# The read-out products of a state-space stage, two units per GpSimd instruction

### What does this kernel compute?

```python
dA = jnp.exp(dt[..., None] * A)
dBu = dt[..., None] * Bs[:, :, None, :] * xi[..., None]
def step(h, inp):
    a, bu, c = inp
    h = a * h + bu
    y = jnp.einsum('bdn,bn->bd', h, c)
    return (h, y)
_, ys = lax.scan(step, h0, (dA_t, dBu_t, C_t))
y = jnp.moveaxis(ys, 0, 1) + xi * D_ssm
y = y * jax.nn.silu(z)
return y @ out_proj_w.T + out_proj_b
```

### What does the change do?

GpSimd makes the read-out products of two neighbouring units in one instruction, with 2 x 396 columns. Both units belong to the same group of four, so they take the same row of `crep`, which is broadcast over the pair. The instruction waits until both scans are done, stands one unit later in GpSimd's program, and raises the semaphore of the finished products by 2.

```diff
--- before.py
+++ after.py
@@ -1279,11 +1279,12 @@
 
                 def output(g):
                     k, w = g // NU, g % NU
-                    pool.wait_ge(scanned, g + 1)
+                    pool.wait_ge(scanned, g + 2)
                     pool.wait_ge(c_got[k % 2], 64 * (k // 2 + 1))
                     after(pool, y_mm, g // 4 + 1 - HCB // 4)
-                    pool.tensor_tensor(hc[:, g % HCB, :], hst[:, g % HSB, :], crep[:, k % 2, w // 4, :],
-                                       ALU.mult).then_inc(hc_done, 1)
+                    pool.tensor_tensor(hc[:, g % HCB:g % HCB + 2, :], hst[:, g % HSB:g % HSB + 2, :],
+                                       crep[:, k % 2, w // 4, :].unsqueeze(1).to_broadcast([P, 2, CH]),
+                                       ALU.mult).then_inc(hc_done, 2)
 
                 def low_part(j):
                     pool.wait_ge(dt_back, j + 1)
@@ -1315,8 +1316,8 @@
 
                 for t in range(-4 * NU, ALL + NU):
                     k, w = t // NU, t % NU
-                    if 0 <= t - 1 < ALL:
-                        output(t - 1)
+                    if t % 2 == 0 and 0 <= t - 2 < ALL:
+                        output(t - 2)
                     if 0 <= k + 2 < NK:
                         if w == 1:
                             low_part(k + 2)
```

### Where does the old version spend its time?

How to read it: one execution, slowest core, us unless ns; L and a number is a source line. 1 busy time by engine, 2 the same in 40 slices (tenths; PEclk the granted TensorE clock), 3 DMA queues, 4 the chain that set the end, 5 groups by cost and what they waited for, 6 DMA issues and landing times. The chain is left out here.

```text
span 2334.6 us, 37453 instructions
## 1 busy us (share of the span) xinstructions
PE 1891.3 (81%) x11004; PEld 777.2 (33%) x11004; DVE 1615.1 (69%) x2337; ACT 1429.1 (61%) x2678; POOL 1168.6 (50%) x1170
## 2 busy tenths in 40 slices
PE   8687887897887887896777777777776697899997
PEld 3354454432454454332222222222221132333333
DVE  5589888634789887434899999999999736311112
ACT  5565665666665665676667666666666376655553
POOL 0276665402666665004998999889998502000000
PEclk9799999898998998996666666666665699899997
DMA  2000000000000000005546455554645000000002
GB/s 65 3 2 5 2 3 3 2 1 2 1 5 2 2 3 1 1 0 117 129 107 132 114 120 123 118 126 106 139 108 131 27 0 0 1 1 1 1 1 56
DMA packets 58373, 102.86 MB, mean 44 GB/s; under 512 B 18496, under 2 KB 36992, under 8 KB 58112
## 3 DMA queue, kind: packets, MB, share of 16 engines
q1 hardware_dynamic: 58240, 101.26, 19.2%
HBM read 84.21 MB, written 17.03 MB: 43 GB/s over the span
## 5 line engine op out<-in xcount | busy, mean ns | idle before, releaser
L1285 POOL TENSOR_TENSOR mb_hc<-mb_hst,mb_crep 128x396 f32<-128x396 f32 x512 | 515.2, 1027 | 49.0 <-DVE mb_hst L1259 24.6
L1259 DVE TENSOR_TENSOR_SCAN mb_hst<-mb_da,mb_carry,mb_dr 128x396 f32<-128x396 f32 x448 | 460.9, 1029 | 33.6 <-ACT mb_carry L1202 26.3
L1145 ACT ACTIVATE mb_da<-mb_rep,a_t 128x396 f32<-128x396 f32 x512 | 308.9, 619 | 172.5 <-DVE mb_hst L1259 168.5
L434 POOL TENSOR_TENSOR at_e<-at_e,at_rc 128x784 f32<-128x784 f32 x128 | 192.1, 1501 | 247.2 <-DVE at_rc L795 247.1
L1245 DVE TENSOR_TENSOR mb_dr<-mb_rep,mb_brep 128x396 f32<-128x396 f32 x512 | 282.9, 553 | 32.8 <-DMA mb_rep<-dt_rows 32.4
L1112 PE MATMUL mb_ysum<-mb_hc,pack_mamba 128*32 128x396 f32 x1024 | 157.8, 701 | 112.8 <-POOL mb_hc L1285 112.6
L531 PE MATMUL at_tp<-pack_base,at_e 128*98 128x128 f32 x1024 | 168.3, 289 | 87.6 <-ACT at_pt L686 46.8
L1102 PE MATMUL mb_brep<-mb_bc,pack_mamba 32*128 32x396 f32 x256 | 180.1, 797 | 46.8 <-DVE mb_dr L1245 46.3
L1450 ACT ACTIVATE me_hid<-me_ps,pack_moe 128x396 f32<-128x396 f32 x256 | 137.1, 586 | 132.0 <-PE me_ps L1408 132.0
L686 ACT ACTIVATE at_pt<-at_tp 98x512 f32<-98x512 f32 x256 | 152.5, 596 | 96.6 <-PE at_tp L531 95.6
L522 PE MATMUL at_scores<-at_km,at_qd 128*128 128x392 f32 x512 | 206.5, 530 | 0.0
(11 more groups left out here) (180 smaller groups left out, 3234.3 us busy)
## 6 DMA issues: line engine op xcount, KB each, us to landing
mb_rep<-dt_rows SPq DMA_DIRECT2D x128, 396.0 KB, 6.9
mb_crep<-c_rows SPq DMA_DIRECT2D x128, 198.0 KB, 8.2
dt_rows<-mb_dtu SPq DMA_DIRECT2D x32, 396.0 KB, 2.4
out_dram<-st_tok SPq DMA_DIRECT2D x32, 99.0 KB
tx_w<-txt_w_dram SPq DMA_DIRECT2D x12, 129.0 KB, 2.1
pack_swin<-swin_dram SPq DMA_DIRECT2D x2, 649.5 KB, 7.5
pack_mamba<-mamba_dram SPq DMA_DIRECT2D x1, 1040.5 KB, 10.1
pack_moe<-moe_dram SPq DMA_DIRECT2D x1, 977.0 KB, 4.8
```

Of the source, the lines that this page charges most:

```text
L434: pool.tensor_tensor(pr, pr, rc[:, buf % 2, :].unsqueeze(2).to_broadcast([P, 2 * NH, WN]), ALU.mult).then_inc(probs, 1)
L1145: act.activation(da[:, g % DAB, :], rep[:, k % 2, w % 4, 0, :], ACT.Exp, scale=p["A"][:, w:w + 1]).then_inc(decay, 1)
L1259: dve.tensor_tensor_scan(hst[:, g % HSB, :], da[:, g % DAB, :], dr[g % DRB][:, :CH], before, ALU.mult, ALU.add).then_inc(scanned, 1)
L1285: pool.tensor_tensor(hc[:, g % HCB, :], hst[:, g % HSB, :], crep[:, k % 2, w // 4, :], ALU.mult).then_inc(hc_done, 1)
```

### How long did it take before?

| | before |
|---|---|
| median of 3 runs | 2337.4 us |
| the profiled execution: time, span | 2336.42 us, 2334.6 us |
| busy over the whole span: PE, DVE, ACT, POOL | 1891.3, 1615.1, 1429.1, 1168.6 us |
| busy in 1400 to 1500 us: PE, DVE, ACT, POOL | 76.26, 94.71, 65.83, 90.88 us |
| granted clock of PE in 1400 to 1500 us | 0.64 |
| scans, first with a carry: count, mean | 448, 1029 ns |
| drive products: count, mean | 512, 553 ns |

### Faster or slower?

About level: a run takes 0.32% more time than it did.

The changed kernel takes 2345.32 us (median of 6 runs, 2342.69 to 2348.43), the kernel before 2337.49 us in the runs beside it. The ratio is 1.0032 with a 95% interval from 1.0021 to 1.0044: slower, by about 8 us. The profiled execution took 2345.7 us, its span is 2343.9 us. One execution of the kernel before, beside the later experiments, took 2855.27 us at a granted clock of 0.545, and no ratio contains it.

A forecast was written before the change was run, and what follows sets the result against it. The prediction took VectorE as setting the pace in the state-space stage, losing mostly carry waits; 2 to 3 us gained in even chunks and a last pair 0.4 us later summed to about 2 us less: 2335.5 us, range 2322 to 2346.

The forecast's parts named there:

- the stages behind the state-space stage: Layer norm and MLP after the state-space stage: the prediction gave them no term and no size.
- the gain that it expected in every second chunk: Even chunks: pairs end some 0.6 us sooner, ScalarE projects sooner, carry waits of about 0.25 us may go; 2 to 3 us.
- VectorE sets the pace and GpSimd's time is not on the path: State-space stage: VectorE busy 94.7 of 100 us; almost none of GpSimd's 130 us saved lies on the path to the end.
- A pair takes 1.52 us: GpSimd's read-out products: a pair takes 1.52 us instead of 2.05, saving about 0.5 us each, 130 us in all.
- In a chunk with a convolution (an odd one) the read-out moves by 0.1 us: Odd chunks: read-out starts near 1404.4 instead of 1404.30, inside 0.19 us of slack; convolution and large carry wait stay.
- the other way to faster: Convolution on TensorE: an earlier start or the higher clock would cut into the 30 us of carry waits; faster overall, 0.27.
- The last pair ends 0.4 us later: End of the state-space stage: the last pair ends 0.4 us later than the last single product.
- The way to the slower side: Odd chunks: a 2.05 us pair delays read-out 1.15 us, convolution about 1 us, 14 times: 2351 us; slower overall, 0.22.

### Why was the prediction wrong?

The prediction said 2335.5 us, about 2 us faster, and the kernel became slower: 2345.32 us against 2337.49 us, ratio 1.0032 (1.0021 to 1.0044). (A pair is the new GpSimd product for two units; a scan is VectorE's instruction that makes the state of one unit; the read-out is TensorE's sum of the products of four units.) Two of its steps failed: the stages behind the state-space stage stood at nothing in its sum, and the gain that it expected in every second chunk came out as a loss. The main cause of the slower time lies behind the stage, in TensorE's clock. The stage ends 2.6 us later (1.8 us from the first scan to the last, 0.8 us from the last scan to the next layer norm). The layer norm after the MLP then runs its first six microseconds at a granted clock of 0.50 instead of 1.00, and from there to the end the kernel takes 391.7 us instead of 388.3. Together with 0.6 us in the layer norm and MLP ahead of it that makes 6.6 us.

Two runs show it. The kernel before with its stage held up by 2.4 us, without any pair, took 2344.15 us and lost 3.7 us in the same place. The changed kernel with single products in the last two of its 32 chunks took 2337.77 us, as fast as before, although its scans were 2.0 us longer than before: it won back 1.6 us behind them. The rest of the difference, up to the 7.8 us of the medians, is within what runs of one kernel differ by: the same changed kernel started its first scan at 1088.8 us in one trace and at 1086.8 us in another.

The stated range reached to 2346 us and so holds the measured time, but that is luck: no term of it stood for what happened behind the stage.

Point by point:

- *VectorE sets the pace and GpSimd's time is not on the path.* The first half held: VectorE is busy for 94.33 of 100 us after the change, and GpSimd's 39 us less of products (515.2 to 476.0 us) brought nothing. The second half was too simple. With the same order and waits but two single products of 1.03 us in the place of each pair, the kernel took 2362.44 us; the moment at which products end does reach VectorE, over the read-out, the convolution and the carry (the last column of each state, which ScalarE copies for a later scan).
- *A pair takes 1.52 us.* It takes 1.865 us. The figure came from another GpSimd product of 784 columns at 1501 ns, and that was a bad stand-in: one of its operands holds one value for every 49 columns, while the pair reads 792 different columns of states and one row of 396 columns twice over. Whether that is why it is cheaper, no run tested. The kernel after has the two sizes of one product: 396 columns more cost 838 ns (1865 less 1027), and only 189 ns are saved for each pair. The Trainium skill, page "GPSIMD Engine Reference", section 3.1, gives about 2.6 cycles for each element of a `tensor_tensor`, which has two inputs, and section 1 a clock of 1.2 GHz; an estimate from that page is 858 ns for 396 columns, and the trace's 838 ns agrees.
- *In a chunk with a convolution (an odd one) the read-out moves by 0.1 us, and the convolution and VectorE's long wait for the carry stay.* The read-out starts 5.7 us after GpSimd's first product of the chunk, where it was 5.0. The slack behind it, 0.19 us in which TensorE's selection of the rows of B waited for VectorE, is used up: over the whole kernel this selection waits for VectorE 1.6 us, where it waited 46.3 us. The convolution starts 0.45 us later as counted from the scan that waits for the carry. But it then takes 4.40 us instead of 5.41, because TensorE's clock rises inside it (0.66 granted on average, not 0.53), and the long wait fell from 2.30 to 1.75 us. A convolution at the higher clock was the other way to faster that the prediction named.
- *In the chunk without one (an even one) the pairs end sooner and the small wait for the carry, 0.25 us, goes, for 2 to 3 us in all.* This step failed in its sign, and the size of the pair is why: four pairs stand between GpSimd's first product of the chunk and the read-out, each 0.34 us longer than assumed. The read-out was to start 0.6 us sooner and starts 0.5 us later (11.53 against 11.00 us after the scan that waits long), ScalarE's copy of the projection behind it 0.5 us later (16.19 against 15.66 us), and the small wait grew to 0.79 us. Between 1120 and 1800 us ScalarE waits 26.0 us for that projection, where it waited 18.6. The two waits for the carry together are as before (2.54 and 2.55 us), and two chunks take 47.8 us in both kernels. That is luck: a gain from the clock in one chunk and a loss from the longer pairs in the other happen to be equal.
- *The last pair ends 0.4 us later.* It was 0.8 us; the size of the pair again.
- *The stages after the stage.* They stood in no term of the sum, and more than half of the loss arose there (3.9 of 6.6 us). The page of the kernel before already showed a granted clock that comes and goes in this part of the span and a TensorE that is busy for most of it; that a shift of the stage's end can cost or give microseconds there was a term to be put into the range at least.
- *The way to the slower side* was named with a mechanism that exists (a pair that saves nothing delays the convolution) and the time of 2351 us; the run with two single products shows that case at 2362.44 us. It is not what happened with the pair itself.

What stays open: why this end of the stage leads to the lower clock and others do not. The layer norm after the MLP began at the full clock in five of the kernels, among them one whose stage ended 27 us later, and at the lower one in the changed kernel, its repetition and the delayed kernel. The difference is there before the MLP: the first 5.4 us of the layer norm right behind the stage had a granted clock of 0.50 in those three traces and of 0.57 to 0.72 in the five others. The time since the start does not decide it alone: this layer norm began at 1857.0 us in the delayed kernel and at 1857.2 us in the one with single products in its last two chunks. Nor does the time since the last scan, as pairs in the last chunk alone gave the changed kernel's 10.7 us and the full clock.

### What carries over to other kernels?

An engine that is nearly full but that the pace-setting engine does not wait for directly need not give anything back when its work shrinks (39 us less of products brought nothing here), and what its work does to the moments at which others start can still cost. When a change moves the end of one stage by a few microseconds, look at the granted clock of the stages behind it before explaining the difference by the stage itself; a plain delay in the old kernel, about as long as the shift, tells the two apart (here 2.4 us of delay cost 6.5 us). A duration is to be taken from rows with the same kind of operands; nearly the same number of columns is not enough (1501 ns at 784 columns in one product, 1865 ns at 792 in the other).

### What did the runs show of the hardware?

A delay of 2.4 us at the end of the stage cost 6.5 us, and a last product that ended 0.8 us later cost nothing: depending on how the stage ended, the layer norm after the MLP ran its first six microseconds at a granted clock of 0.50 or 1.00, with the same matmuls, the same 1.68 us of idle time and the same work ahead of it.

The start of the first scan, behind more than 1,000 us of unchanged program, differed by 4.0 us between eight traces (1084.8 to 1088.8), while the parts behind it agreed to 0.1 us in the two traces of the changed kernel. The trace of the kernel before and the first of the changed kernel are 2.8 us apart there; 1.3 us of that come from the first layer norm of the program, where TensorE leaves the lower clock at another moment. TensorE in the timeline, before and then after:

```profile
33.22 1.14 PE L150 MATMUL ln_var<-ln_sq,pack_base 128*128 128x396 f32 x2
34.19 0.83 PE L144 MATMUL ln_mean<-y,pack_base 128*128 128x396 f32 x2
```

```profile
33.29 1.69 PE L150 MATMUL ln_var<-ln_sq,pack_base 128*128 128x396 f32 x2
34.77 1.53 PE L144 MATMUL ln_mean<-y,pack_base 128*128 128x396 f32 x2
```

Two such matmuls take 0.83 us at the one clock and 1.53 to 1.69 us at the other; before, the change from one to the other falls into the first of these rows (1.14 us, between the two), and after, it comes behind both of them. The Trainium skill, page "TensorE: Matmul & The Clock Gate", Part 1, section "What's actually happening", says that the number of matmuls at the lower clock after a start varies from run to run of one kernel. The traces agree: in the second trace of the changed kernel the `ln_mean` matmuls that took 1.53 us above take 0.83 us. The runs of the kernel before spread over 4 us as well, 2335.45 to 2339.58 us in 21 runs; that this is the reason is not shown.
